# Products of the identity with itself, whose results nothing reads, put ahead of PE's waits in all three layers

## The chip, the cores and the metric

One NeuronCore of a Trainium2 chip runs the whole program. The metric is the device time of one execution in microseconds; the time of a kernel is the median of its runs. The engines are named as the profile names them: PE (the matrix engine; PEld is its weight loads), DVE (VectorE), ACT (ScalarE), POOL (GpSimd) and SP (the queue that issues most transfers). "Granted clock" is the share of its full clock that the chip lets PE have: 1.00 is 2.4 GHz, 0.50 is 1.2 GHz.

## What is computed

Three conditioned transformer blocks in a row and a rotation, on x of shape 4 x 256 x 144 (float32) with 16 heads of 9 dimensions:

```python
x = block(x, c)             # layer 0: attention + MLP
x = block_of_experts(x, c)  # layer 1: attention + 4 experts, each token weighs its best 2
x = block(x, c)             # layer 2: attention with normalised q and k + MLP
U = qr(P).Q                 # 144 x 64
R = expm(A(silu(c) @ W.T + b))          # one 64 x 64 rotation per batch row
x = x + ((x @ U) @ R - x @ U) @ U.T

# a block, for one batch row:
h = ln(x) * (1 + scale) + shift
x = x + gate * (softmax(q @ k.T / 3) @ v) @ W_proj
h = ln(x) * (1 + scale2) + shift2
x = x + gate2 * (gelu(h @ W1 + b1) @ W2 + b2)
```

## The kernel before

The program walks 12 units u (layer u // 4, batch row u % 4; NU is 12 and B is 4). Each engine has one list of instructions, written out in a fixed order; engines meet only at semaphores. The loop over u has 8 steps g (a pair of heads each). In a step PE does work of three units at once: the attention products of unit u (`weights` into the tiles A, `values` into O), the scores of unit u + 1 (`scores`, from which the row maxima nm are taken), and the MLP of unit u - 1 (`mlp_input`, `fc1`, `fc2`; in layer 1 for four experts). At a unit's end stand `maxima(u + 1)` (which transposes nm), the last `values`, `projection(u)`, `input_transposed(u + 3)` and `qk_of(u + 3)`; in layer 0 `qk_of` comes before `projection`. Besides, DVE and POOL work through 64 steps of a QR factorisation, one at most steps g, and near the end PE also computes the matrix exponential (`rotation`, jobs `tay`, `sq`, `vqt` and so on).

Nearly all of PE's results pass through a ring of three tiles D, each of which another engine must have read before PE may write it again. `d_take(name)` waits for the semaphore `d_free` of the next slot in the order `d_order` and returns the tile; `d_give` reports it full. What a job needs besides its slot, it waits for with further `wait_ge`:

```python
def transposed(name, src, n):
    d = d_take(name)
    if src is xh:
        pe.wait_ge(xh_ready, NT * (n + 1))
```

Lines of the profile that matter below: L1942 and L1947 are the two products of `fc1` (float32 and bfloat16), L1733 `scores`, L1745 `maxima`, L1772 `values`, L1758 `weights`, L1977 `projection`, L1661 and L1665 `transposed`, L1685 and L1690 `qk_of`, L1924 the gate product of layer 1, L1965 `fc2`. On DVE, L1208 and L1220 take maxima, L1142 normalises x into xh, L1095 makes the small bfloat16 part h2S of fc1's input, L1248 the last transpose of the attention output oT. On ACT, L929 copies the odd heads' scores out of D.

Of the kernel before, what the change touches and what calls it, by code (L numbers as in the profile page):

```python
# [5 lines left out]
def cond_sequence_kernel(nc, t, out):  # L6
# [25 lines left out]
    B, T, C = 4, 256, 144  # L32
    P = 128
# [6 lines left out]
    NL, NU = 3, 12  # L40
# [73 lines left out]

    NORMALISE_AT = 4


# [99 lines left out]
    with ctx:  # L217
# [1379 lines left out]
        def _(pe):  # L1597
# [24 lines left out]


            def modulation(L):
                name = ("ada", L)
                pe.wait_ge(ada_in[L], 16 * 3)
                if L == 0:
                    pe.wait_ge(silu_done, 2)
                d = d_take(name)
                for cond, w in ((sT, Wada), (sTr, Wadar)):  # L1630
                    for q, s in enumerate(MODS):
                        last = mm(d[32 * q:32 * q + 32, 0:C], cond[:, :], w[:, L, s * C:(s + 1) * C],
                                  start=cond is sT, stop=cond is sTr)
# [19 lines left out]

            def transposed(name, src, n):

                d = d_take(name)
                if src is xh:
                    pe.wait_ge(xh_ready, NT * (n + 1))
# [12 lines left out]

            def qk_of(u):
                L = u // B
                if u % B == 0:
                    pe.wait_ge(qkv_in[L], 16)
                if u == 2 * B:
                    pe.wait_ge(w_in[L], W_IN[L])
                    pe.wait_ge(centred, 2)
                used(pe, ("t1", u))
                c = CH[L]  # L1680
                for j, (lo, hi) in enumerate(QKJ[L]):
                    name = ("qk", u, j)
                    d = d_take(name)
                    for k in range(lo, hi):
# [37 lines left out]

            def scores(u, h):

# [3 lines left out]
                names = [("s", u, h + e) for e in range(2)]  # L1728
                d = [d_take(name) for name in names]
                for k in range(NT):  # L1730
# [6 lines left out]

            def maxima(u):
                name = ("nm", u)
                d = d_take(name)  # L1740
                used(pe, ("s", u, H - 2))
                pe.wait_ge(nm_done, 2 * (u + 1))
# [59 lines left out]
            def rotation(name):  # L1802
                kind = name[0]
                if name in V_JOBS:
                    skew_vectors(name)
                    return

                if kind == "ut":
                    pe.wait_ge(up_in, 16 * (DR - 1))
# [34 lines left out]
                elif kind == "m":  # L1844
                    used(pe, ("gm",))
                d = d_take(name)
                dd = d[0:DR, :]
# [65 lines left out]

            def mlp_input(u):
                L = u // B
                transposed(("t3", u), xh, LN_ORDER.index((2, u)))
                if L == 1:
                    used(pe, ("t3", u))
                    pe.wait_ge(m_in[L], M_IN[L])
                    name = ("gl", u)  # L1920
                    d = d_take(name)
                    for k in range(NT):
# [46 lines left out]

            def projection(u):  # L1970
                name = ("proj", u)
                d = d_take(name)
                pe.wait_ge(oT_done, OG * (u + 1))
                pe.wait_ge(wpg_done, u + 1)
# [19 lines left out]
            pe.wait_ge(consts, CONSTS)  # L1994
            for u in range(NU + 1):
                for g in range(H // 2):
                    if u < NU:
# [3 lines left out]
                    for i in range(3):  # L2001
                        if u + 1 < NU:
                            for h in scores_at(u, g, i)[::2]:
                                scores(u + 1, h)
                        if u >= 1:
# [10 lines left out]
                    if g == 1 and u >= 1:  # L2016
                        mlp_input(u - 1)
                    if u == NU and g == 1:
# [9 lines left out]
                    if g == H // 2 - 1 and u + 1 < NU:  # L2028
                        maxima(u + 1)
                    if u + 3 < NU and g == norm_at(u)[1]:  # L2030
# [7 lines left out]
                if u < NU and norm_at(u)[1] == H // 2:  # L2038
                    projection(u)
                if u + 3 < NU and norm_at(u)[1] == H // 2:  # L2040
                    input_transposed(u + 3)
                if u + 3 < NU:
                    qk_of(u + 3)
                if u < NU and norm_at(u)[1] < H // 2:
                    projection(u)
                if u == NU - 1:
# [41 lines left out]
```

## Time and profile before

| | us |
|---|---|
| median of three runs | 670.33 |
| lowest and highest run | 669.21, 671.13 |
| the profiled execution | 668.94 |
| span of its profile | 667.2 |
| PE busy in it | 461.7 |
| DVE busy | 451.7 |
| ACT busy | 318.7 |
| POOL busy | 272.8 |

The span runs from the first to the last instruction of the core. Busy times are sums over the span, and an idle engine costs something only where another waits for it. A float32 product of PE shows as two records in the profile, a bfloat16 product as one; a weight load precedes each record and appears under PEld.

### The profile page before, as it was taken

The page shows a single profiled execution, that of the slowest core. Times are in us where ns is not written, and L with a number is a line of the kernel's source. Part 1 is how long each engine was busy: PE and PEld are TensorE (multiplying, and loading weights), DVE is VectorE, ACT ScalarE, POOL GpSimd, SP SyncE. Part 2 cuts the span into 40 slices and gives each one's busy share as a digit, 9 for nine tenths or more (in the row PEclk, how much of TensorE's full clock was granted, in tenths as well). Part 3 has the DMA queues.
Part 4 walks back from the last instruction along what each step waited for, and adds up shares of the span by engine and source line. Part 5 has one row for each costly group of instructions (what it writes and reads, how often), then busy time and mean ns, then how long its engine had stood idle before and what let it go on. Part 6 is the DMA issues. An engine that isn't in the chain of part 4 may idle for free.

```text
span 667.2 us, 11082 instructions
## 1 busy us (share of the span) xinstructions
PE 461.7 (69%) x3478; PEld 279.6 (42%) x3478; DVE 451.7 (68%) x1410; ACT 318.7 (48%) x454; POOL 272.8 (41%) x659
## 2 busy tenths in 40 slices
PE   2535966745736747567956987797699566886876
PEld 1302423413413424335744654475367433554544
DVE  7465687878878877766477665667675767647362
ACT  1312532623624525526837773593668275263521
POOL 6310156666656565555442552354235525101100
PEclk9755556756757857767977996698779779679999
DMA  7530621610200101102000020011002000100000
GB/s 197 154 89 1 195 81 44 205 50 7 74 15 28 55 0 55 28 0 81 2 2 0 4 78 2 0 40 44 1 0 69 14 1 29 54 1 1 2 10 27
DMA packets 47515, 29.04 MB, mean 44 GB/s; under 512 B 6036, under 2 KB 45534, under 8 KB 47332
## 3 DMA queue, kind: packets, MB, share of 16 engines
q1 hardware_dynamic: 46486, 27.90, 14.5%
q10 hardware_dynamic: 972, 0.44, 0.4%
q8 instruction: 28, 0.46, 0.3%
q14 instruction: 29, 0.24, 0.1%
HBM read 22.28 MB, written 5.94 MB: 42 GB/s over the span
## 4 chain that ended last, share of the span: by engine, by line
PE 38%; DVE 26%; issue 15%; POOL 11%; ACT 5%; DMA 2%; SPq 2%; ACTq 1%; POOLq 0%; DVEq 0%
PE A L1942 11%; PE D L1965 7%; DVE nm L1208 3%; PE O L1772 3%; PE D L1733 3%; DVE sc L1218 3%; PE A L1947 2%; DVE xh L1142 2%; DVE vb L1410 2%; DVE Pt L1273 2%; PE D L1977 2%; POOL qsc L799 2%; POOL qsc L804 2%; DVE cut L1093 2%; DVE nm L1220 2%
## 5 line engine op out<-in xcount | busy, mean ns | idle before, releaser
L1003 ACT ACTIVATE PT<-A 128x1024 f32<-128x1024 f32 x96 | 98.1, 1022 | 75.9 <-PE A L1758 75.5
L1942 PE MATMUL A<-h2T,W 128*128 128x256 f32 (+1 forms) x240 | 91.1, 474 | 0.4
L1733 PE MATMUL D<-KS,QS 54*128 54x256 bf16 x384 | 45.6, 320 | 62.4 <-DVE nm L1208 57.2
L929 ACT CAST sc<-D 128x512 bf16<-128x512 f32 x96 | 55.8, 584 | 69.2 <-PE D L1733 69.0
L797 POOL TENSOR_SCALAR qsc<-vb 64x1 f32<-64x1 f32 x64 | 19.3, 302 | 162.1 <-DVE vb L1410 162.1
L1208 DVE TENSOR_REDUCE nm<-D 128x2 bf16<-128x512 f32 x96 | 66.3, 691 | 24.6 <-PE D L1733 23.8
L1772 PE MATMUL O<-PT,V 128*32 128x256 f32 x768 | 66.1, 466 | 6.4 <-DVE ob L1239 5.9
L751 POOL TENSOR_TENSOR rstd<-ve,mhalf 128x2 f32<-128x2 f32 x24 | 16.9, 703 | 88.3 <-DVE ve L1134 88.3
L1942 PEld LDWEIGHTS A<-h2T,W 128*128 128x128 f32 (+1 forms) x240 | 42.5, 223 | 23.1 <-issue 18.2
L1733 PEld LDWEIGHTS D<-KS,QS 54*128 54x128 bf16 x384 | 14.9, 101 | 86.4 <-issue 54.8
L959 ACT ACTIVATE G<-A 128x1024 f32<-128x1024 f32 (+1 forms) x48 | 33.4, 701 | 30.6 <-PE A L1947 29.7
L1965 PE MATMUL D<-W,G 128*128 128x144 f32 (+1 forms) x320 | 44.2, 287 | 0.7 <-ACT G L959 0.7
L1758 PE MATMUL A<-QS,KS 55*128 55x256 bf16 x384 | 43.7, 311 | 0.0
L1685 PE MATMUL D<-hT,Wqkv 128*96 128x256 f32 (+1 forms) x80 | 38.4, 580 | 7.5 <-ACT hF L870 6.3
L760 POOL TENSOR_TENSOR parts<-r,parts 96x512 bf16<-96x512 f32 (+2 forms) x24 | 24.0, 1018 | 46.2 <-ACT parts L937 46.2
L1965 PEld LDWEIGHTS D<-W,G 128*128 128x128 f32 (+1 forms) x320 | 40.9, 190 | 4.5 <-issue 1.5
L799 POOL TENSOR_TENSOR qsc<-qsc,phalf 64x1 f32<-64x1 f32 x64 | 37.8, 591 | 5.6 <-POOL qsc L797 0.4
L1947 PE MATMUL A<-h2S,W1S 99*128 99x256 bf16 (+1 forms) x120 | 37.7, 314 | 2.3 <-DVE h2S L1095 2.3
L804 POOL TENSOR_TENSOR qsc<-qsc,mone 64x1 f32<-64x1 f32 x64 | 37.1, 579 | 5.3
L1273 DVE SCALAR_TENSOR_TENSOR Pt<-vb,qsc,Pt 64x143 f32<-64x143 f32 (+31 forms) x64 | 27.0, 422 | 17.4 <-POOL qsc L806 17.1
L1772 PEld LDWEIGHTS O<-PT,V 128*32 128x32 f32 x768 | 26.3, 125 | 27.9 <-issue 18.5
L1003 ACT ACT_TABLE_LOAD x27 | 34.6, 1283 | 0.5
(277 smaller groups left out, 995.8 us busy)
## 6 DMA issues: line engine op xcount, KB each, us to landing
parts_scratch<-parts SPq DMA_DIRECT2D x36, 144.0 KB
QS<-parts_scratch SPq DMA_DIRECT2D x144, 36.0 KB
KS<-parts_scratch SPq DMA_DIRECT2D x132, 36.0 KB
W<-in_L_cond_w_dram SPq DMA_DIRECT2D x10, 288.0 KB
gates<-gates_scratch SPq DMA_DIRECT2D x3, 576.0 KB, 5.3
W<-in_L_cond_W_dram SPq DMA_DIRECT2D x1, 1134.0 KB
WF<-in_L_cond_w_dram SPq DMA_DIRECT2D x5, 216.0 KB
x<-in_x_dram SPq DMA_DIRECT2D x4, 144.0 KB, 3.6
```

Of the source, the lines that this page charges most:

```text
L799: link(nc.gpsimd.tensor_tensor(norm, qsc[:, 0:1], phalf[0:DR, :], ALU.pow))
L804: link(nc.gpsimd.tensor_tensor(g, g, mone[:, :], ALU.pow))
L929: release(nc.scalar.copy(sc[:, h // 2, :, :], D(name)[:, :].rearrange("p (n k) -> p n k", n=NT)), name)
L1003: release(nc.scalar.activation(PT[:, n % NPT, :, :], A(name)[:, :, :], ACT.Exp, scale=SCALE), name)
L1208: release(nc.vector.tensor_reduce(nm[u % 2][:, :, h // 2], D(name)[:, :].rearrange("p (n k) -> p n k", n=NT), AX.X, ALU.max, negate=True), ...
L1273: nc.vector.scalar_tensor_tensor(Pt[:, j + 1:C], vb[:, j + 1:C], w, Pt[:, j + 1:C], ALU.mult, ALU.add).then_inc(qr_done, 1)
L1733: last = mm(d[e][:, k * T:(k + 1) * T], QS[i][rows, h // 2, k * P:(k + 1) * P], KS[i][rows, h // 2, :], start=True, stop=True)
L1758: last = mm(a[:, 2 * e + k, :], KS[i][rows, g, k * P:(k + 1) * P], QS[i][rows, g, :], start=True, stop=True)
L1772: last = mm(O[32 * j:32 * j + 32, :], V[u % 3][:, k, 4 * q + j, :], PT[:, (2 * n + j // 2) % NPT, 2 * (j % 2) + k, :], start=e == 0 and k ...
L1942: mm(o, W1[L][:, e, c * P:c * P + rows], h2T[:, :], start=True, stop=False)
L1947: last = mm(o, W1S[L][:, e, c * P:c * P + rows], h2S[:, :], start=False, stop=True)
L1965: last = mm(o, G[0:rows, at % 2, c, k * P:(k + 1) * P], w2[0:rows, c, :], start=c == 0, stop=c == FC)
```

## The change

A new function issues n products of the 128 x 128 float32 identity with itself into the D slot that a job has just taken, ahead of the job's other waits. The job's own products then overwrite them. A table says how many stand where: 300 products in 57 places.

```diff
+    IDLE_JOBS = {("tay", 6): 8, ("vqt",): 12}
+    def idle_at(u):
+        if u <= B:
+            return {"s": {(2, 0): 2, (5, 2): 8, (6, 2): 6} if u >= 1 else {}, "t3": 8, "nm": 8, "proj": 0, "qk": 0}
+        if u <= 2 * B:
+            first = u == B + 1
+            return {"s": {(1, 0): 8 if first else 2}, "t3": 2 if first else 8, "nm": 6, "proj": 4, "qk": 2}
+        return {"s": {(1, 2): 4} if u == NU - 2 else {}, "t3": 6, "nm": 4, "proj": 4, "qk": 0}
...
+            def keep_clock(into, n):
+                for _ in range(n):
+                    mm(into, ident[:, :], ident[:, :], start=True, stop=True)
...
-            def transposed(name, src, n):
+            def transposed(name, src, n, idle=0):
                 d = d_take(name)
+                keep_clock(d[:, 0:P], idle)
                 if src is xh:
                     pe.wait_ge(xh_ready, NT * (n + 1))
...
-                names = [("s", u, h + e) for e in range(2)]
-                d = [d_take(name) for name in names]
+                d = [d_take(names[0])]
+                keep_clock(d[0][:, 0:P], idle)
+                d.append(d_take(names[1]))
...
             def projection(u, idle):
                 d = d_take(name)
+                keep_clock(d[:, 0:P], idle)
                 pe.wait_ge(oT_done, OG * (u + 1))
```

`maxima`, `qk_of` (first half), the gate product of layer 1 (two products) and the two jobs `tay` 6 and `vqt` of the exponential get theirs in the same way. `qk_of` and the gate product now take their slot before they wait for their input, and `rotation` takes it before its other waits; the order of the jobs and the work of the other engines stay.

On PE, in layer 0, the scores, the MLP's input (L1661) and `fc1` (L1942) stand like this before, in the unit whose copy lies at 163 to 174 us of the trace:

```order
L1733 MATMUL D<-KS,QS 128x256 x4
L1661 MATMUL D<-ident,xh 128x128 x2
L1665 MATMUL D<-ident,xh 96x128 x2
L1758 MATMUL A<-QS,KS 128x256 x4
L1733 MATMUL D<-KS,QS 128x256 x4
```

and like this now (lines further down in the file have moved: L1755 is the old L1733, L1679 the old L1661, L1781 the old L1758, L1639 is the new product):

```order
L1755 MATMUL D<-KS,QS 128x256 x4
L1639 MATMUL D<-ident 128x128 x8
L1679 MATMUL D<-ident,xh 128x128 x2
L1683 MATMUL D<-ident,xh 96x128 x2
L1781 MATMUL A<-QS,KS 128x256 x4
L1639 MATMUL D<-ident 128x128 x2
L1755 MATMUL D<-KS,QS 128x256 x4
```

Eight products stand before the transposes and two before the next pair of scores; nothing else has moved.

On PE, in layer 1, the piece from the unit's last `values` over `projection` (L1977, now L2004) and `qk_of` to the gate product (L1924, now L1950), at 400 to 424 us of the trace, before:

```order
L1772 MATMUL O<-PT,V 32x256 x8
L1977 MATMUL D<-Wpg,oT 128x144 x4
L1661 MATMUL D<-ident,xh 128x128 x2
L1665 MATMUL D<-ident,xh 96x128 x2
L1685 MATMUL D<-hT,Wqkv 72x256
...
L1733 MATMUL D<-KS,QS 128x256 x8
L1661 MATMUL D<-ident,xh 128x128 x2
L1665 MATMUL D<-ident,xh 96x128 x2
L1924 MATMUL D<-Wg,h2T 128x4
```

and now:

```order
L1795 MATMUL O<-PT,V 32x256 x8
L1639 MATMUL D<-ident 128x128 x4
L2004 MATMUL D<-Wpg,oT 128x144 x4
L1679 MATMUL D<-ident,xh 128x128 x2
L1683 MATMUL D<-ident,xh 96x128 x2
L1639 MATMUL D<-ident 128x128 x2
L1705 MATMUL D<-hT,Wqkv 72x256
...
L1755 MATMUL D<-KS,QS 128x256 x8
L1639 MATMUL D<-ident 128x128 x8
L1679 MATMUL D<-ident,xh 128x128 x2
L1683 MATMUL D<-ident,xh 96x128 x2
L1639 MATMUL D<-ident 128x128 x2
L1950 MATMUL D<-Wg,h2T 128x4
```

Here four products stand before the projection, two before q and k, eight before the MLP's transposes and two before the gate product.

## Rows read from the trace of the kernel before

**Rows 1.** The page: PE's busy time, its clock in 40 slices, the chain's shares.

```profile
PE 461.7 (69%) x3478; PEld 279.6 (42%) x3478; DVE 451.7 (68%) x1410; ACT 318.7 (48%) x454; POOL 272.8 (41%) x659
...
PEclk9755556756757857767977996698779779679999
...
PE 38%; DVE 26%; issue 15%; POOL 11%; ACT 5%; DMA 2%; SPq 2%; ACTq 1%; POOLq 0%; DVEq 0%
```

**Rows 2.** PE's two longest waits in total: us, times, longest.

```profile
PE D L1733 <- DVE nm L1208: 57.2, 28, 6.0
PE D L1745 <- DVE nm L1220: 38.7, 12, 5.3
```

**Rows 3.** Stretches at half clock: length, PE, PEld, DVE, ACT, POOL busy, granted clock, DMA.

```profile
167.10:174.00 6.90, 6.07 (x21) 3.14 (x22) 4.70 (x18) 3.86 (x5) 4.69 (x14) 0.51 0.36 104
...
184.20:208.10 23.90, 11.03 (x65) 5.58 (x66) 19.23 (x65) 5.24 (x9) 14.13 (x34) 0.50 0.03 11
399.20:412.90 13.70, 9.34 (x41) 5.97 (x42) 8.75 (x33) 2.54 (x5) 4.38 (x11) 0.50 0.00 1
...
419.70:430.00 10.30, 8.56 (x32) 5.70 (x32) 6.49 (x31) 4.65 (x9) 3.10 (x9) 0.50 0.00 0
...
341.20:348.00 6.80, 4.51 (x28) 3.10 (x20) 4.27 (x18) 0.69 (x2) 3.41 (x9) 0.50 0.02 5
...
460.70:474.30 13.60, 9.58 (x42) 5.98 (x42) 8.39 (x33) 2.54 (x5) 4.21 (x10) 0.50 0.01 1
...
525.50:532.40 6.90, 3.11 (x12) 2.69 (x12) 4.33 (x19) 0.43 (x1) 3.39 (x9) 0.51 0.01 1
...
566.50:576.70 10.20, 8.79 (x90) 5.31 (x92) 7.42 (x17) 3.66 (x5) 2.72 (x5) 0.50 0.31 89
580.10:593.80 13.70, 11.27 (x77) 7.51 (x78) 7.21 (x21) 6.43 (x8) 1.45 (x2) 0.50 0.00 0
```

**Rows 4.** Timeline at full clock: start, us, records; two of PE, one of PEld.

```profile
617.13 1.22 PE L1977 MATMUL D<-Wpg,oT 128*128 128x144 f32 x8 [1.86 <-issue]
...
630.11 2.72 PE L1965 MATMUL D<-W2g,G 128*128 128x144 f32 x20
...
333.89 2.51 PEld L1965 LDWEIGHTS D<-W,G 128*128 128x128 f32 x20 [0.48 <-issue]
```

**Rows 5.** PE's timeline in layer 0, idle time and releaser in brackets.

```profile
165.65 0.41 PE L1661 MATMUL D<-ident,xh 128*128 128x128 f32 x2 [2.60 <-DVE xh L1142]
...
169.70 1.06 PE L1942 MATMUL A<-h2T,W 128*128 128x256 f32 x2
...
170.77 1.06 PE L1942 MATMUL A<-h2T,W 128*128 128x256 f32 x2
```

**Rows 6.** PE's timeline in layer 2, the same line at full clock.

```profile
626.31 0.59 PE L1942 MATMUL A<-h2T,W 128*128 128x256 f32 x2
...
626.85 0.59 PE L1942 MATMUL A<-h2T,W 128*128 128x256 f32 x2
```

**Rows 7.** PEld's timeline in layer 0, the next unit.

```profile
217.17 0.10 PEld L1947 LDWEIGHTS A<-h2S,W1S 99*128 99x128 bf16 x1 [0.51 <-DVE h2S L1095]
```

**Rows 8.** DVE and PE at the end of a unit of layer 0.

```profile
207.67 1.36 PE L1977 MATMUL D<-Wpg,oT 128*128 128x144 f32 x8
...
206.00 0.45 DVE L1248 STREAM_TRANSPOSE oT<-ob 128x256 f32<-128x256 f32 x1
```

**Rows 9.** PE's timeline in layer 1.

```profile
400.04 0.27 PE L1745 MATMUL D<-identb,nm 128*16 128x128 bf16 x1 [2.57 <-DVE nm L1220]
...
403.98 2.26 PE L1977 MATMUL D<-Wpg,oT 128*128 128x144 f32 x8 [1.87 <-issue]
...
420.33 0.69 PE L1661 MATMUL D<-ident,xh 128*128 128x128 f32 x2 [2.80 <-ACT sc L929]
```

**Rows 10.** PE's timeline in layer 2.

```profile
567.37 0.36 PE L1873 MATMUL D<-ident,Vq 64*128 64x64 f32 x1 [5.87 <-DVE Vq L1383]
...
644.86 1.22 PE L1977 MATMUL D<-Wpg,oT 128*128 128x144 f32 x8
```

More of the change, by code:

```diff
@@ L1670, in input_transposed, with qk_of @@
                 transposed(("t1", u), xh, LN_ORDER.index((1, u)))
-            def qk_of(u):
+            def qk_of(u, idle=0):
                 L = u // B
@@ L1678, in qk_of @@
                     pe.wait_ge(centred, 2)
-                used(pe, ("t1", u))
                 c = CH[L]
@@ L1683, in qk_of @@
                     d = d_take(name)
+                    if j == 0:
+                        keep_clock(d[:, 0:P], idle)
+                        used(pe, ("t1", u))
                     for k in range(lo, hi):
@@ L1721, in deviations, with scores @@
                     d_give(last, name)
-            def scores(u, h):
+            def scores(u, h, idle=0):
                 i = u % NQ
@@ L1736, in scores, with maxima @@
                             d_give(last, names[e])
-            def maxima(u):
+            def maxima(u, idle=0):
                 name = ("nm", u)
                 d = d_take(name)
+                keep_clock(d[:, 0:P], idle)
                 used(pe, ("s", u, H - 2))
@@ L1806, in rotation @@
                     return
+                d = d_take(name)
+                if name in IDLE_JOBS:
+                    keep_clock(d[:, 0:P], IDLE_JOBS[name])
                 if kind == "ut":
@@ L1845, in rotation @@
                     used(pe, ("gm",))
-                d = d_take(name)
                 dd = d[0:DR, :]
@@ L1912, in rotate, with mlp_input @@
                 d_give(last, name)
-            def mlp_input(u):
+            def mlp_input(u, idle):
                 L = u // B
-                transposed(("t3", u), xh, LN_ORDER.index((2, u)))
+                transposed(("t3", u), xh, LN_ORDER.index((2, u)), idle)
                 if L == 1:
+                    name = ("gl", u)
+                    d = d_take(name)
+                    keep_clock(d[:, 0:P], 2)
                     used(pe, ("t3", u))
                     pe.wait_ge(m_in[L], M_IN[L])
-                    name = ("gl", u)
-                    d = d_take(name)
                     for k in range(NT):
@@ L1968, in fc2, with projection @@
                     d_give(last, name)
-            def projection(u):
+            def projection(u, idle):
                 name = ("proj", u)
                 d = d_take(name)
+                keep_clock(d[:, 0:P], idle)
                 pe.wait_ge(oT_done, OG * (u + 1))
@@ L1995, in _ @@
             for u in range(NU + 1):
+                idle = idle_at(u)
                 for g in range(H // 2):
@@ L2002, in _ @@
                         if u + 1 < NU:
-                            for h in scores_at(u, g, i)[::2]:
-                                scores(u + 1, h)
+                            for k, h in enumerate(scores_at(u, g, i)[::2]):
+                                scores(u + 1, h, idle["s"].get((g, i), 0) if k == 0 else 0)
                         if u >= 1:
@@ L2016, in _ @@
                     if g == 1 and u >= 1:
-                        mlp_input(u - 1)
+                        mlp_input(u - 1, idle["t3"])
                     if u == NU and g == 1:
@@ L2028, in _ @@
                     if g == H // 2 - 1 and u + 1 < NU:
-                        maxima(u + 1)
+                        maxima(u + 1, idle["nm"])
                     if u + 3 < NU and g == norm_at(u)[1]:
@@ L2038, in _ @@
                 if u < NU and norm_at(u)[1] == H // 2:
-                    projection(u)
+                    projection(u, idle["proj"])
                 if u + 3 < NU and norm_at(u)[1] == H // 2:
@@ L2042, in _ @@
                 if u + 3 < NU:
-                    qk_of(u + 3)
+                    qk_of(u + 3, idle["qk"])
                 if u < NU and norm_at(u)[1] < H // 2:
-                    projection(u)
+                    projection(u, idle["proj"])
                 if u == NU - 1:
```

## The prediction, as it was put on record

> **What bounds the kernel now.** I read the page first. No engine is full: PE is busy for 69% of the span, DVE for 68% [rows 1]. The chain that ended last changes hands all the time: 38% of it is PE, 26% DVE, 11% POOL, 15% issue. So PE's speed counts, but only in stretches. The page's clock line then shows why PE is slow in many of them: only 11 of the 40 slices have 9 tenths of the clock or more, and 27 have 5 to 7 tenths. PE waits often, mostly for DVE's maxima [rows 2], and the clock falls around these waits. The reader is to see two facts together: the waits are hidden or owed to other engines, and the work that comes right after them is paid at half clock.
>
> The table of stretches makes this exact [rows 3]. In layer 0, 167.1 to 174.0 is `fc1` of one unit at half clock, with PE busy for 6.07 of 6.9 us and right behind an idle time of 2.60 us [rows 5]. 184.2 to 208.1 is the rest of the unit, with PE busy for 11.03 of 23.9 us. In layer 1 each unit has a stretch around the last values, the projection and q and k (399.2 to 412.9: 9.34 us busy) and one around the gate product and `fc1` (419.7 to 430.0: 8.56 us busy). In layer 2 there are 566.5 to 576.7 and 580.1 to 593.8. From 593.8 on the clock stays full.
>
> What half clock costs is to be had by comparing a line with itself. The projection's 8 records take 2.26 us at half clock [rows 9] and 1.22 us at full clock [rows 4]. In `fc1`, one column block (two float32 records and one bfloat16 record) starts 1.07 us after the last at half clock, 169.70 to 170.77 [rows 5], and 0.54 us after it at full clock, 626.31 to 626.85 [rows 6].
>
> **What one added product costs.** The trace of before has no product of 128 x 128 by 128 x 128 in a long row. The nearest rows are float32 products with full weight loads and 144 columns: 20 records in 2.72 us at full clock [rows 4], 0.136 us each, and 8 records in 2.26 us at half clock [rows 9], 0.28 us each. A product is two records. So I take 0.27 us at full clock and 0.56 us at half clock; these are also the bounds. 300 products are 81 us of PE's time at full clock and 168 us at half. Eight cost 2.2 us or 4.5 us.
>
> One rule of the Trainium skill speaks against the low price. TensorE: Matmul & The Clock Gate, Part 3, The mechanism, says that a weight load overlaps running matmuls only if it goes to another row group, and an identity over the full array leaves no other. Load and stream would then follow each other: with the 0.126 us of one load here (2.51 us for 20, [rows 4]) and as much again for the columns, eight products would take some 4 us at full clock and would not fit in a 2.60 us wait. The trace disagrees: PEld and PE of L1965 both fill the same time, 2.51 and 2.72 us for 20, with full-array loads.
>
> **Where they lie.** I went through all 57 places in the trace and asked two things: how long PE is idle before the job, and whether the slot is free before that idle time or only ends it. Products come behind the slot's release and ahead of the job's other waits. So where the job waits for data, they fill the wait at no cost; where it waits for the slot itself, they come on top.
>
> Filled waits, at full-clock price: nm before L1745, up to 5.3 us in the first layers for eight products (2.2 us; the twelve waits are 38.7 us in all, the longest 5.3, [rows 2]) and 2.57 us in layer 1 for six (1.6 us) [rows 9]; xh before L1661 in layer 0, 2.60 us for eight (2.2 us) [rows 5]; the projection of layer 1, 1.87 us for four (1.1 us) [rows 9]; `vqt`, 5.87 us idle for twelve (3.2 us) [rows 10], of which the slot is free for the last 3. The work that hides them is DVE's and POOL's. If the clock were half, the eight before L1661 would come out 1.9 us late, and the six before L1745 in layer 1 0.8 us.
>
> On top: in layer 1, L1661 waits for ACT's copy of an odd head's scores, which is the slot itself [rows 9]. There eight products delay the MLP's transposes, and behind them the gate product, `fc1`, ACT's gelu and the experts. In the last unit the projection at 644.86 starts with its slot long free and no wait worth naming [rows 10], so four products cost 1.1 us. The two before scores in layer 0 also stand behind the slot, but `fc1`'s first bfloat16 product waits for DVE's h2S anyway [rows 7], which covers 0.5 us. The six ahead of the last scores of a unit of layer 0 are off the path: DVE comes to these scores only behind its cuts and the division of the attention output.
>
> **The sum**, against the profiled execution's own 668.94 us:
>
> - `fc1` of layer 0 and of the first unit of layer 1 runs at half clock in five units. The wait that precedes it is filled. Saved per unit: three blocks at 1.07 - 0.54 = 0.53 us, and some 0.4 us for the last block and the scores; the first block is bound by h2S. 5 x 2.0 = 10.0 us.
> - The end of a unit in layer 0 (values, q and k, projection). The projection starts at 207.67, while oT is there at 206.45 [rows 8], so at full clock at most 1.2 us are to be had there and a little at the r parts, 1.6 us in all. The stretch is thin (11.03 of 23.9 us busy), so I expect full clock only half of the time. 5 x 0.8 = 4.0 us.
> - The same place in layer 1: four stretches with 4.51, 9.34, 9.58 and 3.11 us busy [rows 3], 26.5 us; twice the clock halves them, 13.3 us at most. I take two thirds, since q and k also wait for DVE's hS, which stays unfilled: 8.8 us.
> - The gate product and `fc1` in layer 1: three stretches, 8.56 us busy for one. At most 4.3 us are gained, but the eight products on top cost 2.2 us at full and 4.5 us at half clock, and they stand behind an idle time of 2.80 us that nothing fills, because the slot is what is late. So they probably begin at half clock and bring the clock up only for what follows. I take a loss of 0.5 us each: -1.5 us.
> - Layer 2: 8.79 and 11.27 us busy [rows 3], 20.1 us, 10.0 us at most. DVE's part of the chain is large here, and the products before `tay` 6 and two of the L1661 have no wait of their own; I take half: 5.0 us.
> - The last unit: -1.1 us.
>
> Together 10.0 + 4.0 + 8.8 - 1.5 + 5.0 - 1.1 = 25.2 us. Some of each gain will end in a new wait for DVE, whose 451.7 us of work do not shrink [rows 1]; I take off 15%: 21.4 us. That gives 647.5 us for an execution like the profiled one, and, as the median of the runs shown lies 1.4 us above it, 649 us for the median (3.2% less).
>
> **Rivals.**
>
> *DVE and POOL set the pace.* The clock rises, but in layers 0 and 2 the row maxima, the cuts and the QR steps run without a break, and only layer 1, where PE is the chain's main part, gains. Then about 8.8 - 1.5 + 5 us remain, 12 us: 658. For it: DVE is busy for 19.23 of 23.9 us in the thin stretch [rows 3]. Against: it is busy for only 4.70 of 6.9 us while `fc1` runs at half clock.
>
> *The clock stays full nearly everywhere,* also behind ACT's wait in layer 1. Then the halves come whole: 10 + 8 + 13.3 + 3 x 2.1 + 10 - 1.1 = 46 us, less 15%, 39 us: 631.
>
> *Slower: the products do not count for the clock.* Then PE stays at half clock and each product costs 0.56 us. Those on top and those that outgrow their wait are paid: in layer 0 1.9 us before L1661 in four units, in layer 1 4.5 us + 0.8 us in three units, in layer 2 and the end some 10 us: 7.6 + 15.9 + 10 = 33 us, of which I let a third be hidden: 692. It turns at about half: if fewer than half of the half-clock stretches are lifted, costs and gains cancel. For it: no stretch of the trace holds such products alone. Against: the long float32 rows of `fc2` with the same kind of record run at full clock [rows 4].
>
> A rule of the skill bears on this rival: TensorE: Matmul & The Clock Gate, Part 4, says that transposes on PE do not bring the full clock, and a transpose is a product with an identity. By that rule, if it held for these plain products too, this rival would come about. No row here tells a plain product with the identity from others.
>
> *No change,* gains and exposed products cancelling: 670.
>
> **Chances.** Likeliest, the forecast of 649, with 640 to 655 as its own range: 0.50. DVE and POOL: 0.21, 655 to 666. Clock full nearly everywhere: 0.15, 628 to 640. No change: 0.05. Slower: 0.09. The range that leaves out two in ten reaches from 632 to 665. About 0.3% (2 us) is what a measurement of this kernel can tell from no change. Faster: 0.86; within it: 0.05; slower: 0.09.
>
> **What would show it.** PE busy up by 70 to 110 us, mean clock from 0.77 to 0.88 or more. Groups of L1639 of eight in about 2.2 us. In layer 0 `fc1` blocks 0.54 us apart, and no fall of the clock after the wait for xh. In layer 1 the projection in 1.2 us; its eight products before L1661 on the chain, at half clock, and ACT in front of them. At the end L1639 on the chain before the last projection. Wrong would be: groups of eight in 4 us at full clock, a clock that stays at half behind filled waits, or a chain in layer 0 that DVE holds without waiting once for PE.

## The result and the profile after

| | before | after |
|---|---|---|
| median of 12 runs each, same chip | 670.0 | 665.57 |
| lowest and highest run | 668.11, 671.69 | 659.84, 668.29 |
| profiled execution | 668.94 | 666.27 |
| span of its profile | 667.2 | 664.6 |
| granted clock, mean over the span | 0.766 | 0.854 |

The ratio is 0.9929, with a 95% interval of 0.9911 to 0.9947: faster by 0.7%, 4.4 us and not the 21 us of the forecast. The median lies 0.6 us above the range, and in the band of the rival "DVE and POOL set the pace".

Both programs have two levels some 6 us apart, before at 668 to 672 us (all its 12 runs here) or at 674 to 679 (58 of the 83 beside the experiments below), after at about 660 or at 663 to 668, so a ratio below is read together with the profile.

The page after: busy times, the clock in 40 slices, the chain's shares (compare [rows 1]), then the group of the products.

```profile
PE 517.5 (78%) x4078; PEld 343.9 (52%) x4078; DVE 450.8 (68%) x1410; ACT 318.8 (48%) x454; POOL 274.7 (41%) x659
...
PEclk9755557869878789798997997999799788899998
...
PE 35%; DVE 28%; POOL 15%; issue 12%; ACT 4%; DMA 2%; SPq 2%; ACTq 1%; POOLq 0%; DVEq 0%
...
L1639 PE MATMUL D<-ident 128*128 128x128 f32 x600 | 99.8, 326 | 26.8 <-DVE nm L1220 18.9
```

The clock rises from the seventh slice on, as it should. PE is busy for 55.8 us more, of which the products are 99.8 us; the rest of PE's work shrank by 44 us. But the chain gives little of that back: PE's share fell from 38% to 35%, while DVE's rose from 26% to 28% and POOL's from 11% to 15%.

PE's waits after (compare [rows 2]: 57.2 and 38.7 us); the products stand in the last row's wait:

```profile
PE D L1755 <- DVE nm L1220: 31.3, 19, 5.9
...
PE D L1639 <- DVE nm L1220: 18.9, 10, 3.2
```

The same stretches of the program after (columns as in [rows 3]; in the order `fc1` and the rest of a unit in layer 0, the end of a unit and `fc1` in layer 1, then layer 2 around `vqt`):

```profile
164.00:170.60 6.60, 5.22 (x25) 3.18 (x26) 5.63 (x24) 3.79 (x5) 3.53 (x9) 0.74 0.38 108
181.90:206.00 24.10, 16.50 (x117) 11.95 (x115) 19.86 (x66) 5.54 (x10) 14.15 (x35) 0.75 0.04 11
392.00:405.50 13.50, 9.71 (x56) 6.49 (x55) 9.01 (x34) 2.54 (x5) 4.65 (x12) 0.75 0.00 1
413.00:424.00 11.00, 10.28 (x60) 8.06 (x61) 6.64 (x30) 5.22 (x9) 1.98 (x5) 0.87 0.00 0
...
560.00:578.00 18.00, 16.19 (x154) 12.31 (x154) 11.03 (x30) 4.50 (x6) 3.31 (x7) 0.73 0.23 68
```

The clock is 0.73 to 0.87 where it was 0.50, so it rose but did not stay full. How little of it reached the end is seen from the units' lengths.

**Where the time went.** "Second profile" is a later profile of the changed program, taken from a run of 660.05 us. I measure progress by the starts of the twelve projections and give each part of the program as its change against the profiled execution of before. Layer 0 is from the projection of unit 0 to that of unit 5, layer 1 from unit 5's to unit 8's, layer 2 from unit 8's to unit 11's.

| kernel | start | layer 0 | layer 1 | layer 2 | last projection |
|---|---|---|---|---|---|
| after | -0.3 | -7.3 | -0.3 | +4.9 | -3.1 |
| after, second profile | -0.2 | -8.3 | -0.2 | 0.0 | -8.8 |

Layer 0 gave half of its 14.0 us, layer 1 nothing instead of 7.3, and layer 2, in which the last unit's loss is counted, lost 4.9 us or gave nothing instead of 5.0 less 1.1.

**Layer 0: the chain is DVE's and POOL's.** Before and after, the chain at the end of the same unit (start, us, what): first before, then after.

```profile
183.91 0.63 DVE xh L1142 x2
...
207.59 0.33 POOL qsc L806
207.93 2.67 issue
210.64 0.71 POOL rstd L751
211.38 1.85 DVE xh L1142 x2
...
216.24 1.15 PE A L1942 x2
...
231.58 0.63 DVE xh L1142 x2
```

```profile
181.95 0.63 DVE xh L1154 x2
...
205.63 0.33 POOL qsc L818
205.96 1.63 issue
207.63 0.72 POOL rstd L763
208.37 1.82 DVE xh L1154 x2
...
227.90 0.35 DVE xh L1154
```

From xh to POOL's last QR operation it is 24.02 us before and 24.01 after: the clock changes nothing there, as no matmul is on the chain. Then comes the wait for the projection and what follows it; the projection starts 0.3 us behind oT instead of 1.2 (204.79 and 204.49; before, [rows 8]), and the wait shrank by 1.04 us. From the next xh on, the chain ran through `fc1` before and runs through POOL's QR step now, and the 20.20 us became 19.53. `fc1` did get its full clock in this unit, and 0.67 of the 2.0 us are left.

It did not get it in every unit. From the start of the first to the start of the last of its five column blocks `fc1` took 4.89, 5.10, 5.10, 5.10 and 4.13 us in the five units before, and takes 4.38, 3.85, 2.75, 2.76 and 4.45 us after: full clock throughout in two of five, 6.1 us less in all. In layer 0 PE waits a second time between the transposes and `fc1`, for DVE's maxima (1.33 us before, 1.35 us after). Ahead of two `fc1` of after, PE's timeline shows this wait; the first of them begins at half clock, the second runs at full:

```profile
166.41 0.92 PE L1639 MATMUL D<-ident 128*128 128x128 f32 x4 [1.35 <-DVE nm L1220]
...
169.02 1.06 PE L1968 MATMUL A<-h2T,W 128*128 128x256 f32 x2
...
212.59 0.71 PE L1639 MATMUL D<-ident 128*128 128x128 f32 x4 [1.33 <-DVE nm L1220]
...
214.26 0.60 PE L1968 MATMUL A<-h2T,W 128*128 128x256 f32 x2
```

In the second profile three of the five are at full clock. The two profiles differ most in the first unit of layer 1: 4.45 us in the first, 2.70 in the second. The stretch between projections that holds it changed by +0.4 and by -2.4 us.

**Layer 1: POOL first, then the products themselves.** PE's and POOL's timelines at the end of a unit after (compare [rows 9]):

```profile
396.80 1.25 PE L2004 MATMUL D<-Wpg,oT 128*128 128x144 f32 x8 [1.25 <-DVE oT L1260]
398.75 0.56 PE L1679 MATMUL D<-ident,xh 128*128 128x128 f32 x2 [0.70 <-DVE xh L1154]
...
400.83 1.13 PE L1705 MATMUL D<-hT,Wqkv 128*72 128x256 f32 x2 [0.25 <-ACT hF L882]
402.51 0.43 PE L1710 MATMUL D<-hS,WqkvS 99*72 99x256 bf16 x1 [0.55 <-DVE hS L1107]
```

```profile
393.86 0.29 POOL L809 TENSOR_SCALAR qsc<-vb 64x1 f32<-64x1 f32 x1 [1.20 <-DVE vb L1422]
...
396.89 0.33 POOL L818 TENSOR_SCALAR qsc<-qsc,below 64x1 f32<-64x1 f32 x1
397.18 0.70 POOL L763 TENSOR_TENSOR rstd<-ve,mhalf 128x2 f32<-128x2 f32 x1
```

The projection takes 1.25 us instead of 2.26, and there it ends: xh for the next transposes waits for rstd, which POOL computes behind a QR step of 3.4 us. POOL's order was the same before, but there it was hidden:

```profile
404.01 0.71 POOL L751 TENSOR_TENSOR rstd<-ve,mhalf 128x2 f32<-128x2 f32 x1
```

```profile
404.81 0.62 DVE L1142 TENSOR_SCALAR xh<-x,mv,rstd 128x144 f32<-128x144 f32 x2 [0.93 <-POOL rstd L751]
```

The projection started together with rstd (403.98) and ran to 406.24, and xh was ready at 405.43, 0.8 us earlier. Now the transposes have a wait of their own of 0.70 us, unfilled, in all three units. In this one q and k run at half clock again, as the timeline shows. In the two others, and in all three of the second profile, q and k run at full clock behind the same wait, and layer 1 gains no more there (-0.2 us). So the half clock of q and k is not what kept layer 1 from gaining. The chain (start, us, what) shows this unit, and then the eight products behind ACT's copy:

```profile
402.94 0.85 PE D L1705 x2
...
412.53 0.48 ACT sc L941
413.06 3.41 PE D L1639 x16
416.47 0.22 PE D L1679 x2
```

**Layer 2: the twelve products outgrew their place once.** PE's timeline at `vqt`, after and in the second profile of the same program:

```profile
560.01 5.49 PE L1639 MATMUL D<-ident 128*128 128x128 f32 x24 [2.89 <-DVE nm L1220]
```

```profile
555.97 2.94 PE L1639 MATMUL D<-ident 128*128 128x128 f32 x24 [2.90 <-DVE nm L1220]
```

Both waits are of one length; the clock at their end is not. In the first, Vq was ready at 562.93, and the twelve products end at 565.50, 2.6 us late. That is not the whole of it. From Vq to the next projection the first profile takes 15.5 us, 3.0 more than the second (12.5); from the projection before to Vq, ahead of these products, it takes 42.1 us, 3.2 more (38.9).

### The profile page after: what moved, and what is told of

The parts are those of the page before. It is cut to its first block, busy times and chain, and to the rows that moved or that the text cites. A ratio compares the mean times of both kernels' runs of the same rounds, so it can differ in the third digit from the quotient of the medians.

```text
span 664.6 us, 12253 instructions
## 1 busy us (share of the span) xinstructions
PE 517.5 (78%) x4078; PEld 343.9 (52%) x4078; DVE 450.8 (68%) x1410; ACT 318.8 (48%) x454; POOL 274.7 (41%) x659
## 4 chain that ended last, share of the span: by engine, by line
PE 35%; DVE 28%; POOL 15%; issue 12%; ACT 4%; DMA 2%; SPq 2%; ACTq 1%; POOLq 0%; DVEq 0%
PE A L1968 8%; PE D L1991 7%; PE D L1639 4%; DVE nm L1220 3%; DVE vb L1422 3%; DVE xh L1154 3%; DVE Pt L1285 3%; DVE sc L1230 3%; POOL qsc L811 3%; POOL qsc L816 2%; PE D L1755 2%; PE O L1795 2%; PE A L1973 2%; POOL rstd L763 2%; DVE cut L1105 2%
## 5 line engine op out<-in xcount | busy, mean ns | idle before, releaser
L1639 PE MATMUL D<-ident 128*128 128x128 f32 x600 | 99.8, 326 | 26.8 <-DVE nm L1220 18.9
L1639 PEld LDWEIGHTS D<-ident 128*128 128x128 f32 x600 | 88.8, 231 | 40.5 <-DVE nm L1220 21.9
L1968 PE MATMUL A<-h2T,W 128*128 128x256 f32 (+1 forms) x240 | 80.7, 429 | 0.4
L1755 PE MATMUL D<-KS,QS 54*128 54x256 bf16 x384 | 42.5, 301 | 36.3 <-DVE nm L1220 31.3
L1795 PE MATMUL O<-PT,V 128*32 128x256 f32 x768 | 59.4, 429 | 1.0 <-ACT PT L1015 0.5
L1968 PEld LDWEIGHTS A<-h2T,W 128*128 128x128 f32 (+1 forms) x240 | 37.9, 200 | 19.6 <-issue 13.3
L1755 PEld LDWEIGHTS D<-KS,QS 54*128 54x128 bf16 x384 | 14.1, 98 | 55.7 <-issue 30.2
L1781 PE MATMUL A<-QS,KS 55*128 55x256 bf16 x384 | 41.4, 296 | 0.0
L1705 PE MATMUL D<-hT,Wqkv 128*96 128x256 f32 (+1 forms) x80 | 33.5, 518 | 5.0 <-ACT hF L882 5.0
L1973 PE MATMUL A<-h2S,W1S 99*128 99x256 bf16 (+1 forms) x120 | 35.1, 293 | 2.7 <-DVE h2S L1107 2.7
```

The lines of the kernel that those rows point to most:

```text
L1639: mm(into, ident[:, :], ident[:, :], start=True, stop=True)
L1755: last = mm(d[e][:, k * T:(k + 1) * T], QS[i][rows, h // 2, k * P:(k + 1) * P], KS[i][rows, h // 2, :], start=True, stop=True)
L1795: last = mm(O[32 * j:32 * j + 32, :], V[u % 3][:, k, 4 * q + j, :], PT[:, (2 * n + j // 2) % NPT, 2 * (j % 2) + k, :], start=e == 0 and k ...
L1968: mm(o, W1[L][:, e, c * P:c * P + rows], h2T[:, :], start=True, stop=False)
L1973: last = mm(o, W1S[L][:, e, c * P:c * P + rows], h2S[:, :], start=False, stop=True)
```

## The experiments

Ratios are against before on the same chip and in the same measurement; "layer 1" in a table is its change against the first profile of before, as above.

**Layer 0 alone.** The rows of layers 1 and 2, the jobs and the gate product get none.

```diff
-    IDLE_JOBS = {("tay", 6): 8, ("vqt",): 12}
+    IDLE_JOBS = {}
...
-            return {"s": {(1, 0): 8 if first else 2}, "t3": 2 if first else 8, "nm": 6, "proj": 4, "qk": 2}
-        return {"s": {(1, 2): 4} if u == NU - 2 else {}, "t3": 6, "nm": 4, "proj": 4, "qk": 0}
+            return {"s": {}, "t3": 0, "nm": 0, "proj": 0, "qk": 0}
+        return {"s": {}, "t3": 0, "nm": 0, "proj": 0, "qk": 0}
```

> Products only in the units up to u = 4 (layer 0 and the passage to layer 1); layers 1 and 2 and the two jobs have none. Theory A (each layer's part adds up as the unit periods of the two traces show it): the last maxima of this part come 7.5 us earlier (333.3 for 340.8 us), so some 7 us faster than before, 663 us, ratio 0.989. Theory B (the gain of a stretch is taken back later, because another engine was bound anyway): under 3 us faster, 667 to 670.

Measured: 665.93 us, ratio 0.987 (0.9818 to 0.9921). Layer 0 gains 6.8 us by itself, layer 1 is unchanged (+0.4), and layer 2 runs at the upper level (+4.5). This is theory A, with 6.8 us for the 7.5.

**Layer 1 alone.** The same edit on the two jobs and on the rows of layers 0 and 2 (that of layer 2 is shown); units 5 to 8 and the gate product keep theirs.

```diff
-        return {"s": {(1, 2): 4} if u == NU - 2 else {}, "t3": 6, "nm": 4, "proj": 4, "qk": 0}
+        return {"s": {}, "t3": 0, "nm": 0, "proj": 0, "qk": 0}
```

> Products only in units 5 to 8 (the code's second branch, and those at the gate product). Theory A: the unit periods of layer 1 changed by +0.5, -1.2 and +0.4 us with the change, so nothing, within 1.5 us of before. Theory C (layer 1's place gains as predicted, and only the run-in from layer 0 hid it): 6 us or more faster, 664 or less.

Measured: 673.07, ratio 0.9978 (0.9948 to 1.0008). Layer 1: -0.4 us. The nothing, theory A, is layer 1's own and not what layer 0 leaves over.

**Layer 2 alone.** The same on the rows of layers 0 and 1; the jobs keep theirs, the gate product doesn't.

```diff
-                    keep_clock(d[:, 0:P], 2)
+                    keep_clock(d[:, 0:P], 0)
```

> Products only in units 9 to 12 and in the jobs tay 6 and vqt. Theory A: the unit that holds tay 6 and vqt is 5.5 us longer with the change and the next 1.7 us shorter, the last 0.9 us longer: 3 to 5 us slower than before, 673 to 675 us. Theory D (the +5.5 us is only a shift in where the clock's changes fall, and not the products' own time): within 1.5 us of before.

Measured: 670.77, ratio 0.9935 (0.9904 to 0.9966). The profile is theory D's. The group before `vqt` took 2.94 us here, and layer 2 as a whole +0.3 us against the lower level of before. All 12 runs lie between 668.5 and 672.3, though 23 of the 29 of before beside them were above 673: beyond keeping the kernel at its lower level the products bring nothing, and the ratio below 1 comes from the upper level of before.

**Small products.**

```diff
-                    mm(into, ident[:, :], ident[:, :], start=True, stop=True)
+                    mm(into[0:32, 0:32], identb[0:32, 0:32], identb[0:32, 0:32], start=True, stop=True)
```

> All 300 products stay where they are, but each multiplies a 32 x 32 corner of the bfloat16 identity with itself: the same number of instructions and slots, hardly any work for PE. Theory A (the clock answers to the work of the products): mean clock back near 0.77 and the time within 2 us of before, 669 to 672. Theory E (the gain comes from PE's instruction stream or from taking the slots earlier): the gain of 4.7 us stays.

Measured: 680.04, ratio 1.0076 (1.0048 to 1.0104), clock 0.765.

```profile
PEclk9955866757857857676975996697789788889788
```

300 products in the same places, and the clock does not rise. The time grew by 3.8 us against the 676.26 of before beside it, more than the 2 us that theory A allowed. So it is not the earlier slot or the order that helps but the clock, and a small bfloat16 product does not bring it.

**The parts of the change that were suspects.** The change without the products of `tay` 6 and `vqt` (`IDLE_JOBS = {}`); the change without the eight before the MLP's transposes in units 6 to 8 (first piece below); and POOL's rstd ahead of its last QR step in units 5 to 8, in after and in before (the rest):

```diff
-            return {"s": {(1, 0): 8 if first else 2}, "t3": 2 if first else 8, "nm": 6, "proj": 4, "qk": 2}
+            return {"s": {(1, 0): 8 if first else 2}, "t3": 2 if first else 0, "nm": 6, "proj": 4, "qk": 2}
...
+                    early = u + 3 < NU and norm_at(u)[0] == H // 2 - 1
+                    if early and g == H // 2 - 1:
+                        deviation(LN_ORDER.index((1, u + 3)))
...
-                    if u + 3 < NU and g == norm_at(u)[0]:
+                    if u + 3 < NU and g == norm_at(u)[0] and not early:
```

> The change without the 8 products before tay 6 and the 12 before vqt; all else as changed. Theory A (these 20 products are paid for: the 12 ran at half clock and ended 2.5 us after Vq was there, the 8 stand on the chain for 2.0 us): 3 to 5 us faster than the change, some 661 us where the change has 665.6. Theory D (they only cost where the clock happens to be at half, and elsewhere keep it up): within 1.5 us of the change.

> The change without the 8 products before the MLP's transposes in units 6 to 8 of layer 1, where the slot is what PE waits for. Theory A (their 3.4 us each on the chain buy full clock for the gate product and fc1, and the two cancel, as the unit periods say): within 2 us of the change. Theory B (they are plainly on top): 6 us or more faster than the change.

> The change, and in units 5 to 8 POOL computes the deviation for the input of unit u + 3 ahead of its last QR step and not behind it. Theory A (in layer 1 PE's faster values and projection end in a wait for xh, which POOL releases only after its QR step): xh comes up to 2 us earlier and three to four units are 1 to 2 us shorter each, 4 to 6 us faster than the change. Theory F (q and k wait for the chain over ACT and DVE anyway): under 1.5 us.

> The kernel before, with POOL's deviation of units 5 to 8 moved in the same way and no added products. Theory A: PE's transposes there start 0.5 us behind xh already, so at most 0.5 us per unit, under 2 us faster than before. Theory G (POOL's order is worth as much without the products): 4 us or more faster than before.

| measured | us | ratio (95%) | layer 1 | against what was expected |
|---|---|---|---|---|
| no jobs | 664.39 | 0.9841 (0.98 to 0.9883) | +0.8 | theory D: 1.2 us under the change's 665.57 |
| without the eight | 659.24 | 0.9799 (0.9749 to 0.9848) | -2.9 | theory B by the median (6.3 us under the change), but 2.6 us are layer 1 and 4.7 us are layer 2, at its lower level here |
| rstd ahead, after | 657.97 | 0.9768 (0.9719 to 0.9817) | -3.5 | theory A, and more (7.6 us under the change); 3.1 us are layer 1 and 5.0 us layer 2 |
| rstd ahead, before | 676.27 | 1.0016 (0.9982 to 1.0051) | 0.0 | theory A |

The last is the control: at before's pace the order of POOL's operations is worth nothing, and only once PE is quicker does it cost. POOL's and PE's timelines with rstd ahead, in after:

```profile
395.86 0.70 POOL L763 TENSOR_TENSOR rstd<-ve,mhalf 128x2 f32<-128x2 f32 x1 [2.59 <-DVE ve L1149]
396.55 0.41 POOL L809 TENSOR_SCALAR qsc<-vb 64x1 f32<-64x1 f32 x1
```

```profile
397.40 1.25 PE L2007 MATMUL D<-Wpg,oT 128*128 128x144 f32 x8 [1.25 <-DVE oT L1263]
398.49 0.38 PE L1682 MATMUL D<-ident,xh 128*128 128x128 f32 x2
...
402.00 0.60 PE L1708 MATMUL D<-hT,Wqkv 128*72 128x256 f32 x2
```

The transposes follow the projection without a wait, and q and k run at full clock.

**The same programs again, and the removals together.** The change again, before again, the change with both removals of layer 1, and that with six products at `vqt` and none at `tay` 6:

```diff
-    IDLE_JOBS = {("tay", 6): 8, ("vqt",): 12}
+    IDLE_JOBS = {("vqt",): 6}
```

> The changed kernel once more, on the chip and beside the runs of the other experiments of this call. If the size of its gain is its own: 0.993 of before, as in the first measurement. If, as I think by now, it depends on where the clock's changes fall against the program (before has been at 670 in one measurement and at 675 to 676 in two others): a ratio of 0.980 to 0.990 beside a before of 675, with a spread of 5 us or more over its runs.

> The kernel before once more, as a kernel of its own, for a profile of the slower of its two levels (near 669 and near 676). Theory A: a profile at 676 differs from the first one only from 590 us on, where the clock falls once or twice in the last two units and the last projection and the rotation's products run at half; the units ahead have the same lengths to 0.1 us. Theory H: the whole program is longer, by 1% in each unit.

> The change with POOL's deviation ahead of the QR step in units 5 to 8 and without the 8 products before the MLP's transposes in units 6 to 8. If the two add up (each was 5 us or more under the change's first median): 655 us or less, ratio to before 0.972 or less. If both merely moved the same stretch of half clock in layer 2: no faster than either alone, 657 to 660 us.

> As the kernel before it in this call, with 6 products before vqt in place of 12 and none before tay 6. Theory A (products that outgrow their wait are paid): 1 to 3 us faster than its neighbour, since 6 fit in the wait at either clock. Theory D: the clock then falls in the wait of vqt, and it is 1 to 3 us slower.

| measured | us | ratio (95%) | layer 1 | against what was expected |
|---|---|---|---|---|
| the change again | 666.0 | 0.9904 (0.9865 to 0.9943) | -0.2 | between the two ratios named, beside a before of 670.98 and not 675; its runs spread over 8.3 us |
| before again | 675.96 | 1.0038 (0.9997 to 1.0078) | 0.0 | theory A |
| both removals | 655.55 | 0.9751 (0.9703 to 0.9799) | -6.7 | they add up; the ratio is above the 0.972 named |
| `vqt` 6, `tay` 6 none | 655.42 | 0.9751 (0.9704 to 0.9798) | -6.6 | neither theory: 0.1 us from its neighbour |

The repeated programs were profiled at 660.05 and 676.31, each at its other level. Up to 590 us before is the same to 0.1 us after a start that is 0.9 us later; then the clock falls twice more, in the last two units (0.73 from 617 to 645 us, where the first profile has 1.00 from 616 to 640), they take 4.25 us longer, and what stands behind the last projection takes 2.2 us longer. Its clock line, to be laid beside that of [rows 1]:

```profile
PEclk9755556757857857767976987796799778687798
```

**What is left.** Six products instead of twelve at `vqt`, all else as in the change; layer 1 alone with rstd ahead; the same without the eight; and the best so far with rstd ahead in every layer:

```diff
-    IDLE_JOBS = {("tay", 6): 8, ("vqt",): 12}
+    IDLE_JOBS = {("tay", 6): 8, ("vqt",): 6}
...
-                    early = u + 3 < NU and norm_at(u)[0] == H // 2 - 1
-                    if early and g == H // 2 - 1:
+                    early = u + 3 < NU
+                    if early and g == norm_at(u)[0]:
```

> The change with 6 products before vqt in place of 12. Theory A (at the usual level, where 12 at half clock end 2.5 us after Vq is there, the excess is the products' own): some 2.5 us faster than the change, 663 to 664, and its two levels lie closer together. Theory D (the 6 us between the change's runs near 660 and near 666 come from where the clock falls around this unit, not from these products): median within 1 us of the change, 665 to 667.

> Products in units 5 to 8 alone (as in the run that had no measurable gain, 0.998), and POOL's deviation ahead of its QR step there. Theory A (what the prediction missed in layer 1 is the wait for xh behind POOL): 3 to 5 us faster than that run, ratio 0.991 to 0.994. Theory F (q and k, at half clock again by then, take it back): ratio 0.996 or more.

> As the run before it, without the 8 products that stand behind the late slot in units 6 to 8. If these 8 cost 1 us more than they bring, as two unit periods said (-1.0, -1.4 us, and -0.2 for the third): another 2 to 3 us, ratio 0.987 to 0.991. If they pay for themselves: no difference to its neighbour.

> The fastest kernel so far (655.4 us: POOL's deviation moved in layer 1, no products before the MLP's transposes of layer 1, 6 before vqt, none before tay 6), with POOL's deviation ahead of its QR step in the other layers too. If the same wait for xh holds in layer 0 (there the chain passes from POOL's QR step over rstd to xh as well): 2 to 5 us faster, 651 to 653. If DVE, which then runs without a break, only meets the QR step's result later: within 1 us, or slower.

| measured | us | ratio (95%) | layer 1 | against what was expected |
|---|---|---|---|---|
| `vqt` 6 | 664.11 | 0.9827 (0.9787 to 0.9866) | +0.8 | theory A by the median; its levels do not lie closer together |
| layer 1, rstd ahead | 674.05 | 0.9972 (0.995 to 0.9993) | -3.5 | theory A in layer 1 (3.1 us), but the time is that of the run without it (673.07) |
| the same, without the eight | 662.86 | 0.9801 (0.9778 to 0.9824) | -6.3 | 11 us instead of 2 to 3; 2.8 us are layer 1 |
| rstd ahead in all layers | 664.26 | 0.9823 (0.9801 to 0.9845) | -6.2 | slower, as the second alternative allowed |

With six products the unit of `vqt` took +0.3 us. With twelve it took +5.6, +2.5 and, in four profiles, -0.5 to -0.6, so +5.6 is the exception. Two of the six runs with six products were still at 670 and 672, so the number of products there is not shown to be the cause. In layer 1 alone with rstd ahead, layer 2 took 5.2 us more than before, and 2.2 us more in the run without it: what layer 1 gave is lost there. The last kernel is 8.8 us behind the same without rstd ahead in layers 0 and 2 (655.42, in another measurement), and 6.5 us of that are layer 0 in the profiles: there the chain is the QR steps, and rstd ahead of them delays each (layer 0 -1.8 us instead of -8.4).

How the eight products in layer 1 weigh against what they buy, in PE's timeline with them and without them:

```profile
419.07 3.78 PE L1642 MATMUL D<-ident 128*128 128x128 f32 x16 [2.75 <-ACT sc L944]
422.64 0.63 PE L1682 MATMUL D<-ident,xh 128*128 128x128 f32 x2
...
427.19 0.59 PE L1971 MATMUL A<-h2T,W 128*128 128x256 f32 x2
```

```profile
414.95 0.44 PE L1682 MATMUL D<-ident,xh 128*128 128x128 f32 x2 [2.30 <-ACT sc L944]
...
421.58 1.06 PE L1971 MATMUL A<-h2T,W 128*128 128x256 f32 x2
```

In this unit they buy `fc1` at full clock (0.59 against 1.06 us for two records) and cost 3.78 us ahead of it, and layer 1 is quicker with `fc1` at half clock. In the first of the three units the same kernel pays for its eight products and has `fc1` mostly at half clock, 1.06 us for two records from 367.53 on; in the profile without the jobs' products this is so in two units of three. Between these two kernels the medians differ by 11 us, of which layer 1 is 2.8; 5.3 us are layer 2, which ran at the upper level in the one and at the lower in the other, though neither has a product there. In the profiles a further 0.9 us are layer 0 and 1.7 us the start.

All profiles together, layer 1 alone (unit 5's projection to unit 8's, in us against before):

| what layer 1 has | profiles | change |
|---|---|---|
| no products | before again, rstd ahead in before, layer 0 alone, layer 2 alone | 0.0, 0.0, +0.4, 0.0 |
| products as in the change | after, again, layer 1 alone, no jobs, `vqt` 6 | -0.3, -0.2, -0.4, +0.8, +0.8 |
| without the eight | one | -2.9 |
| rstd ahead | with all layers, layer 1 alone | -3.5, -3.5 |
| both | four | -6.7, -6.6, -6.3, -6.2 |

The two causes add up: 2.6 and 3.1 us alone, 5.9 to 6.4 us together. With both away layer 1 gives 6.2 to 6.7 us.

## Why the forecast missed

The forecast of 649 and its range missed. Of the 25.2 us of the sum, taken by the last projection, the first profile has 3.1 and the second 8.8. The step that failed most is the end of a unit in layer 1; `fc1` of layer 0 and layer 2 failed as well.

- *The mechanism.* It held: the clock went from 0.766 to 0.854, and only with the large products. The mean of 0.88 or more that was forecast the second profile has (0.89) and the first has not (0.854), and PE's busy time rose by 55.8 us and not by 70 to 110. Products cost what was taken: 16 records in 2.05 us at full clock are 0.26 us a product (0.27), and 5.49 us for twelve are 0.46 us (at most 0.56). Eight took 2.05 us at full clock and not 4. The rival in which the products do not count for the clock is out. The Trainium skill (TensorE: Matmul & The Clock Gate, Part 4) says of transposes that they do not bring the full clock; the plain products with the identity did here (0.766 to 0.854), and no run held transposes alone.
- *`fc1` of layer 0, 10.0 us.* This step failed twice. The sum took `fc1` to run at full clock in all five units once the wait for xh was filled, and took PE's second wait, 1.33 us for DVE's maxima right before `fc1`, only as the place where two products cost something, not as one in which the clock may fall: full clock throughout came in two units of five, in the second profile in three, and PE saved 6.1 and 8.1 us from the first to the last block. And the chain left PE for POOL's QR step: 0.67 us remained of 2.0 in the unit whose chain is shown, where from 208.37 to 227.90 it holds no product at all. That is close to the sign of being wrong that I had named. The rival "DVE and POOL set the pace" named this mechanism, but expected the gain in layer 1 instead, so that the median fell into its band is luck.
- *The end of a unit in layer 0, 4.0 us.* It held where it was looked at: 1.04 us against 0.8. Together layer 0 gave 6.8 to 9.7 us in the nine profiles that have its products and POOL's old order there, against 14.0.
- *The end of a unit in layer 1, 8.8 us.* This is the step that failed most. I took DVE's hS for the only wait left there, and did not look at POOL, whose rstd stands behind a QR step: at before's pace xh was ready 0.8 us before the projection ended. Once PE was quicker, rstd began 0.4 us after the projection (397.18 and 396.80); with rstd ahead of the QR step it begins 1.5 us before it (395.86 and 397.40), and the transposes come 0.9 us sooner behind the projection's start (1.09 us against 1.95). Over three units that is 2.6 of the 3.1 us that the move of rstd brings.
- *The eight on top in layer 1, -1.5 us.* Undersized. They ran at half clock for most of their 3.41 us, as was said, and did not bring the full clock to every `fc1` behind them; removing them brought 2.6 us in one pair and 2.8 to 3.2 in the others, so the term measures about -2.6 to -3.2 us. With both causes away, layer 1 gives 6.2 to 6.7 us: what was expected of the clock there, 8.8 us less 15%, 7.5 us, was not far off, but it needed another kernel.
- *Layer 2, 5.0 us.* Failed. In the second profile the clock is 1.00 from 553.90 to 572.00, around `vqt`, and the unit is 0.6 us shorter. From Vq ready to oT ready it is 12.5 us against 13.4, and DVE's own list mostly fills it (DVE is busy for 13.48 of the 18.10 us): maxima, Z and the division. The busy time of PE at half clock [rows 3] did not tell that. And what is won behind Vq is in part paid ahead of it, where the eight products of `tay` 6 stand: 38.9 us from the projection to Vq, against 38.5 before and 38.0 in the profile with no products at the jobs. With the last unit left out, layer 2 gives 0.7 to 1.1 us in the four profiles with twelve products that are at the lower level (second profile, layer 2 alone, without the eight, rstd ahead), and loses 3.9 us in the first.
- *The last unit, -1.1 us.* Right: +0.94 us.
- *The baseline.* The profile of before was one at the lower level. With the products of layer 2 alone no run was at the upper one, and that gain, about 4 us in the last two units, is in no sum made from one profile: there it is the whole gain. But all five runs of layer 1 alone with both removals, which has no product in layer 2, are low as well (660.99 to 663.57), so products there are not the only thing that keeps the upper level away.

What was not settled: what decides whether the clock falls at `vqt` and in the first unit of layer 1 after the change. It fell there in one profile of two of the same program. Of the 5.7 us between these two only the place is shown: 6.2 us in the unit of `vqt` (3.2 ahead of Vq and 3.0 behind it) and 1.0 in layer 0, less 1.4 in the unit behind `vqt`.

## What to carry to other kernels

A stretch at half clock is worth its halved length only if PE is on the chain through all of it; before a term is booked, read when the next engine's input would be ready if PE came earlier, and what stands in front of it in that engine's list. Products that filled a wait for data were nearly free here as long as they ended before the wait did. The eight behind a late slot took 3.2 to 3.8 us each time and brought less than they cost, so they are left out. With the change kept in layer 0, in the waits of layer 1 and in layer 2, rstd ahead of the QR step in units 5 to 8 and the eight products gone, the kernel takes 655.6 us, 2.5% less than before (ratio 0.9751). The before beside it has runs at both levels; against the profile of before at the lower level, its own profile (655.99 us) is 12.95 us, or 1.9%, shorter.

## What the runs showed of the hardware

- PE took a chain of plain identity products at 0.128 us a record at full clock (16 in 2.05 us), with a full weight load before each, in the pace of the other float32 products (0.136 us with 144 columns). At half clock it was 0.236 us (16 in 3.78 us).
- 300 products of 32 x 32 in bfloat16 (17.3 us busy in all) left the clock at 0.765; 300 of 128 x 128 in float32 brought 0.854.
- With a wait of 1.33 to 1.35 us just ahead of it, the same line of `fc1` ran at full clock in one unit (0.60 us for two records) and began at half in another (1.06 us) of the same execution.
- One program has two levels of time, 668 to 672 and 674 to 679 us. In a profile of each the units are alike to 0.1 us up to 590 us (but for a start 0.9 us later), and behind it the upper one has the lower clock and is 4.25 us longer in two units and 2.2 us longer after them. The shares of the levels moved between measurements: 0 of 12, 23 of 29, 13 of 17, 10 of 23 and 12 of 14 runs at the upper one (one more run of before in the last measurement took 784.97 us and is left out).
